# Inverse deviations as exp(-ln(x)/2) from one ScalarE table set, in an eight-core token, attention and mixture-of-experts kernel

### What does this kernel compute?

```python
def _layernorm(x, axis=-1, eps=1e-05):
    m = jnp.mean(x, axis=axis, keepdims=True)
    v = jnp.var(x, axis=axis, keepdims=True)
    return (x - m) / jnp.sqrt(v + eps)
...
h = _L0_tok_ref(x, Wq, Wk)            # 4 layers of one-head causal attention
h = h + _L0_attn_ref(_layernorm(h))   # 16 heads, 2 key heads, width 32, rope
h = h + _L0_ffn_ref(_layernorm(h))    # the block below
...
def rmsnorm(h, w, eps=1e-06):
    var = jnp.mean(h * h, axis=-1, keepdims=True)
    return w * (h * jax.lax.rsqrt(var + eps))
...
h = rmsnorm(x, ln1_w); q = rmsnorm(h @ wq, qnorm_w); k = rmsnorm(h @ wk, knorm_w); v = h @ wv
x1 = x + attention(rope(q), rope(k), v) @ wo        # 16 heads, 4 key heads, width 128
t = rmsnorm(x1, ln2_w)
sig = sigmoid(t @ router_w)                         # 8 experts, the top 2 by sig + bias
moe = sum over experts of combine * ((silu(t @ wg) * (t @ wu)) @ wd)
return x1 + moe
```

### What was edited?

Sqrt on ScalarE followed by a reciprocal on VectorE becomes Ln on ScalarE followed by Exp with scale -0.5 on ScalarE. One set that holds both functions is loaded at the start. In the experts the set of Silu, that of Ln and Exp, and that of Silu again are loaded by hand. The factors' reciprocal becomes a copy. The other places (norm of queries, moments) change in the same way as the one of the keys below. The functions of the change:

```diff
+LN_AND_EXP = "natural_log_exp_and_others"
...
         @block.scalar
         def _(act):
+            act.preload_act_table_set(LN_AND_EXP)
             act.wait_ge(w_in[0], 16)
...
-            dve.wait_ge(moments.std_ok, 1)
-            dve.reciprocal(rstd[:], moments.std[:]).then_inc(rstd_ok, 1)
-            dve.wait_ge(rstd_ok, 1)
+            dve.wait_ge(moments.rstd_ok, 1)
...
-    def deviate(self, act, eps, eps_ok):
+    def invert(self, act, eps, eps_ok):
 
         act.wait_ge(self.ok, QT)
         act.wait_ge(eps_ok, 2)
-        act.activation(self.std[:], self.mv[:, :, 1], ACT.Sqrt, bias=eps).then_inc(self.std_ok, 1)
+        act.activation(self.log[:], self.mv[:, :, 1], ACT.Ln, bias=eps).then_inc(self.log_ok, 1)
+        act.wait_ge(self.log_ok, 1)
+        act.activation(self.rstd[:], self.log[:], ACT.Exp, scale=-0.5).then_inc(self.rstd_ok, 1)
...
                     act.wait_ge(squared, 2)
-                    act.activation(xstd[:], ratio[:], ACT.Sqrt, bias=eps[:, 1:2]).then_inc(xstd_ok, 1)
+                    act.activation(xlog[:], ratio[:], ACT.Ln, bias=eps[:, 1:2]).then_inc(x_log, 1)
+                    act.wait_ge(x_log, 1)
+                    act.activation(xinv[:], xlog[:], ACT.Exp, scale=-0.5).then_inc(x_inv, 1)
 
                     act.wait_ge(x_ok, SLOTS)
...
-                    act.activation(kstd[:, one], ssk[:, one], ACT.Sqrt, bias=eps[:, 1:2], scale=few[:, SLOTS + n, OF_KEYS:OF_KEYS + 1]).then_inc(k_std, 1)
+                    act.activation(klog[:, one], ssk[:, one], ACT.Ln, bias=eps[:, 1:2], scale=few[:, SLOTS + n, OF_KEYS:OF_KEYS + 1]).then_inc(k_log, 1)
+                    act.wait_ge(k_log, n + 1)
+                    act.activation(kroot[:, one], klog[:, one], ACT.Exp, scale=-0.5).then_inc(k_root, 1)
...
-                dve.wait_ge(moments.std_ok, 1)
-                dve.reciprocal(all_of(RSTD), moments.std[:]).then_inc(few_ok, 1)
+                dve.wait_ge(moments.rstd_ok, 1)
+                dve.tensor_copy(all_of(RSTD), moments.rstd[:]).then_inc(few_ok, 1)
                 dve.wait_ge(few_ok, 2)
                 dve.tensor_tensor(ratio[:], moments.mv[:, :, 1], all_of(RSTD), ALU.mult).then_inc(squared, 1)
                 dve.wait_ge(squared, 1)
                 dve.tensor_tensor(ratio[:], ratio[:], all_of(RSTD), ALU.mult).then_inc(squared, 1)
-                dve.wait_ge(xstd_ok, 1)
-                dve.reciprocal(xinv[:], xstd[:]).then_inc(few_ok, 1)
+                dve.wait_ge(x_inv, 1)
+                dve.tensor_tensor(all_of(FACTOR), all_of(RSTD), xinv[:], ALU.mult).then_inc(few_ok, 1)
                 dve.wait_ge(few_ok, 3)
-                dve.tensor_tensor(all_of(FACTOR), all_of(RSTD), xinv[:], ALU.mult).then_inc(few_ok, 1)
-                dve.wait_ge(few_ok, 4)
                 for i, (to, count) in enumerate(((OF_QUERIES, NQ), (OF_KEYS, NK))):
                     dve.scalar_tensor_tensor(out=all_of(to), in0=all_of(FACTOR), scalar=1.0 / count, in1=all_of(FACTOR), op0=ALU.mult, op1=ALU.mult).then_inc(few_ok, 1)
-                dve.wait_ge(few_ok, 6)
+                dve.wait_ge(few_ok, 5)
...
-                    dve.wait_ge(k_std, n + 1)
-                    dve.reciprocal(kinv[:, one], kstd[:, one]).then_inc(k_inv, 1)
-                    dve.wait_ge(k_inv, 2 * n + 1)
-                    dve.tensor_tensor(kinv[:, one], kinv[:, one], few[:, SLOTS + n, FACTOR:FACTOR + 1], ALU.mult).then_inc(k_inv, 1)
-                    dve.wait_ge(k_inv, 2 * n + 2)
+                    dve.wait_ge(k_root, n + 1)
+                    dve.tensor_tensor(kinv[:, one], kroot[:, one], few[:, SLOTS + n, FACTOR:FACTOR + 1], ALU.mult).then_inc(k_inv, 1)
+                    dve.wait_ge(k_inv, n + 1)
...
-            act.activation(ew.std[:], ew.ssx[:], ACT.Sqrt, bias=eps[:, 1:2], scale=1.0 / D).then_inc(ew.std_ok, 1)
+            act.activation(ew.log[:], ew.ssx[:], ACT.Ln, bias=eps[:, 1:2], scale=1.0 / D).then_inc(ew.log_ok, 1)
+            act.wait_ge(ew.log_ok, 1)
+            act.activation(ew.rstd[:], ew.log[:], ACT.Exp, scale=-0.5).then_inc(ew.rstd_ok, 1)
...
             for e in range(E):
+                if e < 2:
+                    act.preload_act_table(ACT.Silu)
                 act.wait_ge(g_done, e + 1)
...
                 if e == 0:
+                    act.preload_act_table_set(LN_AND_EXP)
                     act.wait_ge(l_done, 1)
                     act.activation(grow[:].rearrange("p t e -> p (t e)"), L_bank[:, 0:T * E], ACT.Exp, scale=-1.0).then_inc(grown, 1)
...
-            dve.wait_ge(ew.std_ok, 1)
-            dve.reciprocal(rstd[:], ew.std[:]).then_inc(inverted, 1)
-            dve.wait_ge(inverted, 1)
+            dve.wait_ge(ew.rstd_ok, 1)
```

More of the change, by code:

```diff
@@ L334, in _ @@
             slots(slot)
-            moments.deviate(act, eps[:, 0:1], eps_ok)
+            moments.invert(act, eps[:, 0:1], eps_ok)
         @block.vector
@@ L464, in attention_stage @@
         mv = moments.mv
-        rstd = m.sb("rstd", [P, QT])
+        rstd = moments.rstd
         X_bank, Q_bank, Y_bank = m.bank("X_bank"), first.Q_bank, first.Y_bank
@@ L472, in attention_stage @@
         O_bank = m.bank("O_bank")
-        rstd_ok, centred = m.sem("rstd_ok"), m.sem("centred")
+        centred = m.sem("centred")
         x_done, x_hi, x_lo, proj_done = m.sem("x_done"), m.sem("x_hi"), m.sem("x_lo"), first.proj_done
@@ L707, in _ @@
             slots(slot, project)
-            moments_out.deviate(act, eps[:, 0:1], eps_ok)
+            moments_out.invert(act, eps[:, 0:1], eps_ok)
         @block.vector
         def _(dve):
-            dve.wait_ge(moments.std_ok, 1)
-            dve.reciprocal(rstd[:], moments.std[:]).then_inc(rstd_ok, 1)
-            dve.wait_ge(rstd_ok, 1)
+            dve.wait_ge(moments.rstd_ok, 1)
             def project(j, step, i):
@@ L791, in __init__ @@
         m = Stage(nc, ctx, stage)
-        self.stat, self.mv, self.std = m.sb("stat", [P, QT, 6]), m.sb("mv", [P, QT, 2]), m.sb("std", [P, QT])
-        self.stat_ok, self.ok, self.std_ok = m.sem("stat_ok"), m.sem("ok"), m.sem("std_ok")
+        self.stat, self.mv, self.log, self.rstd = m.sb("stat", [P, QT, 6]), m.sb("mv", [P, QT, 2]), m.sb("log", [P, QT]), m.sb("rstd", [P, QT])
+        self.stat_ok, self.ok, self.log_ok, self.rstd_ok = m.sem("stat_ok"), m.sem("ok"), m.sem("log_ok"), m.sem("rstd_ok")
     def take(self, dve, H, j):
@@ L913, in block_project @@
         k_square, q_square = m.sb("k_square", [P, D]), m.sb("q_square", [P, D])
-        ratio, xstd, xinv = (m.sb(x, [P, QT]) for x in ("ratio", "xstd", "xinv"))
+        ratio, xlog, xinv = (m.sb(x, [P, QT]) for x in ("ratio", "xlog", "xinv"))
         few = m.sb("few", [P, SLOTS + QT, 5])
         MEAN, RSTD, FACTOR, OF_QUERIES, OF_KEYS = range(5)
-        ssk, kstd, kinv = (m.sb(x, [P, QT]) for x in ("ssk", "kstd", "kinv"))
-        ssq, ssqs, qstd, qinv = m.sb("ssq", [P, SLOTS, QUERIES]), m.sb("ssqs", [P, SLOTS]), m.sb("qstd", [P, SLOTS]), m.sb("qinv", [P, SLOTS])
+        ssk, klog, kroot, kinv = (m.sb(x, [P, QT]) for x in ("ssk", "klog", "kroot", "kinv"))
+        ssq = m.sb("ssq", [P, SLOTS, QUERIES])
+        ssqs, qlog, qroot, qinv = (m.sb(x, [P, SLOTS]) for x in ("ssqs", "qlog", "qroot", "qinv"))
         X_bank = [m.bank(f"X_bank{i}") for i in range(2)]
         banks = [m.bank(f"bank{i}") for i in range(BANKS)]
-        ln1_in, tabs_in, few_ok, squared, xstd_ok = (m.sem(x) for x in ("ln1_in", "tabs_in", "few_ok", "squared", "xstd_ok"))
+        ln1_in, tabs_in, few_ok, squared, x_log, x_inv = (m.sem(x) for x in ("ln1_in", "tabs_in", "few_ok", "squared", "x_log", "x_inv"))
         part, chosen, normed, x_ok = (m.sem(x) for x in ("part", "chosen", "normed", "x_ok"))
@@ L928, in block_project @@
         k_done, v_done, v_hi, v_lo = m.sem("k_done"), m.sem("v_done"), m.sem("v_hi"), m.sem("v_lo")
-        k_sum, k_std, k_inv, k_left = m.sem("k_sum"), m.sem("k_std"), m.sem("k_inv"), m.sem("k_left")
-        q_done, q_sum, q_sums, q_std, q_inv, q_left = (m.sem(x) for x in ("q_done", "q_sum", "q_sums", "q_std", "q_inv", "q_left"))
+        k_sum, k_log, k_root, k_inv, k_left = m.sem("k_sum"), m.sem("k_log"), m.sem("k_root"), m.sem("k_inv"), m.sem("k_left")
+        q_done, q_sum, q_sums, q_log, q_root, q_inv, q_left = (m.sem(x) for x in ("q_done", "q_sum", "q_sums", "q_log", "q_root", "q_inv", "q_left"))
         turned, cosed, roped = m.sem("turned"), m.sem("cosed"), m.sem("roped")
@@ L1083, in _ @@
                     act.wait_ge(q_sums, n + 1)
-                    act.activation(qstd[:, one], ssqs[:, one], ACT.Sqrt, bias=eps[:, 1:2], scale=few[:, n, OF_QUERIES:OF_QUERIES + 1]).then_inc(q_std, 1)
+                    act.activation(qlog[:, one], ssqs[:, one], ACT.Ln, bias=eps[:, 1:2], scale=few[:, n, OF_QUERIES:OF_QUERIES + 1]).then_inc(q_log, 1)
+                    act.wait_ge(q_log, n + 1)
+                    act.activation(qroot[:, one], qlog[:, one], ACT.Exp, scale=-0.5).then_inc(q_root, 1)
         @block.vector
@@ L1166, in _ @@
```

(12 more changed lines are left out.)

### What does the profiler show before the change?

One profiled execution on the slowest core, in us unless ns is written; L12 is line 12 of the kernel. 1 busy time (PEld: TensorE's weight loads), 2 busy tenths in 40 slices (PEclk: granted clock), 3 DMA queues, 4 the chain that ended last, 5 costly groups with the idle time before them and its releaser, 6 DMA issues. The chain is left out here.

```text
span 481.6 us, 7380 instructions; the slowest of 8 cores (474.6 to 481.6 us)
## 1 busy us (share of the span) xinstructions
PE 389.1 (81%) x2496; PEld 328.5 (68%) x2496; DVE 291.3 (60%) x688; ACT 238.0 (49%) x547; POOL 164.8 (34%) x108
## 2 busy tenths in 40 slices
PE   0799999767487789896199996678799968989995
PEld 0688989656375666665177884566687748989993
DVE  2465655634746778782556675798877635942422
ACT  2277775413656576963023443867455433463510
POOL 1255672001334243333003221395300000778750
PEclk9999999997778998998689999779899997899998
DMA  7910000008700000000610000690000009764001
GB/s 217 296 32 1 1 1 0 1 0 262 264 1 1 2 1 0 3 1 1 147 49 1 1 2 0 181 307 19 1 1 2 0 13 271 270 204 162 1 0 44
DMA packets 25060, 33.29 MB, mean 69 GB/s; under 512 B 4672, under 2 KB 15168, under 8 KB 24896
## 3 DMA queue, kind: packets, MB, share of 16 engines
q1 hardware_dynamic: 25024, 32.83, 22.6%
HBM read 32.30 MB, written 0.52 MB: 68 GB/s over the span
## 5 line engine op out<-in xcount | busy, mean ns | idle before, releaser
L757 DVE CUSTOM_DVE_ANT_0 at_Pr<-at_S_bank,all_mask 128x128 f32<-128x128 f32 (+3 forms) x64 | 30.7, 488 | 28.9 <-PE at_S_bank L609 28.7
L1477 POOL TENSOR_TENSOR ew_Wd_l<-ew_Wd_in,ew_Wd_h 128x1024 fp32r<-128x1024 f32 x8 | 19.9, 2487 | 69.0 <-ACT ew_Wd_h L1467 69.0
L886 POOL TENSOR_TENSOR bw_W_l<-bw_W_in,bw_W_h 128x1024 fp32r<-128x1024 f32 x12 | 28.5, 2374 | 41.6 <-DVE bw_W_h L882 41.6
L699 ACT ACTIVATE at_Pr<-at_Pr,at_least 128x128 f32<-128x128 f32 (+3 forms) x64 | 36.0, 562 | 8.8 <-DVE at_least L757 8.4
L1472 POOL TENSOR_TENSOR ew_W_l<-ew_W_in,ew_W_h 128x2048 fp32r<-128x2048 f32 x7 | 32.4, 4624 | 13.7 <-ACT ew_W_h L1462 13.7
L165 POOL TENSOR_TENSOR tok_E_l<-all_H,tok_E_h 128x512 fp32r<-128x512 f32 x16 | 21.3, 1333 | 45.2 <-ACT tok_E_h L325 24.6
L1346 ACT ACTIVATE ba_Pr<-ba_Pr,ba_least 128x256 f32<-128x256 f32 (+1 forms) x32 | 19.7, 617 | 26.6 <-DVE ba_least L1382 26.4
L615 PE MATMUL at_T_bank<-all_ident,at_Pr 128*128 128x128 f32 x160 | 29.5, 286 | 1.9 <-ACT at_Pr L699 1.2
L1388 DVE TENSOR_SCALAR ba_Pr<-ba_Pr,ba_rden 128x256 f32<-128x256 f32 (+1 forms) x32 | 28.9, 904 | 0.0
L70 PE MATMUL bp_bank<-bw_W_h,bp_XT_l 128*128 128x512 f32 x64 | 26.4, 413 | 0.6 <-DVE bp_XT_l L1147 0.6
L1304 PE MATMUL ba_T_bank<-all_ident,ba_Pr 128*128 128x128 f32 x96 | 17.2, 290 | 11.7 <-DVE ba_PT_l L1392 11.4
(11 more groups left out here) (269 smaller groups left out, 1360.1 us busy)
## 6 DMA issues: line engine op xcount, KB each, us to landing
bw_W_in<-in_blk_w SPq DMA_DIRECT2D x6, 1024.0 KB, 15.0
bw_W_in<-in_blk_wo SPq DMA_DIRECT2D x8, 512.0 KB, 10.0
ew_W_in<-in_wg SPq DMA_DIRECT2D x8, 512.0 KB, 7.2
ew_W_in<-in_wu SPq DMA_DIRECT2D x8, 512.0 KB, 8.5
ew_Wd_in<-in_wd SPq DMA_DIRECT2D x8, 512.0 KB, 8.3
tok_W_in<-in_tok_w SPq DMA_DIRECT2D x1, 1536.0 KB, 13.4
aw_W_in<-in_attn_w SPq DMA_DIRECT2D x1, 1280.0 KB, 17.9
bp_norm<-in_blk_norm SPq DMA_DIRECT2D x1, 1280.0 KB, 8.4
```

The lines of the kernel that those rows point to most:

```text
L699: act.activation(Pr[s % NP][:, 0:n], Pr[s % NP][:, 0:n], ACT.Exp, bias=least[:, one], scale=-1.0, accum_out=den[:, j % 2, h:h + 1])\
L757: dve.tensor_tensor_reduce(out=Pr[s % NP][:, 0:n], in0=S_bank[s % 2][:, 0:n], in1=mask[:, SEQ - n:SEQ], scale=-SCALE, scalar=-MASKED, op0= ...
L886: pool.tensor_tensor(self.piece(self.W_l, i), self.piece(self.W_in, i), self.piece(self.W_h, i).bitcast(F32), ALU.subtract).then_inc(self. ...
```

### What were the times without the change?

| what | value |
|---|---|
| median of 3 runs | 483.13 us (483.13 to 484.29) |
| the profiled execution | 483.46 us, span of its slowest core 481.6 us |
| spans of the 8 cores | 474.6 to 481.6 us |
| granted TensorE clock | 0.921 to 0.936 |
| busy, slowest core | PE 389.1, PEld 328.5, DVE 291.3, ACT 238.0, POOL 164.8 us |
| table loads (ACT_TABLE_LOAD) | 9, each 1283 ns: L288, L805 twice, L699, L1346, L1371, L1602, L1596 twice |
| chain that ended last | ends in the experts; its longest piece is DMA ew_Wd_in<-in_wd, 2% of the span |

### What happened to the run time?

Faster: a run takes 0.78% less time than it did.

The kernel after takes 480.56 us in the median of 14 runs, the kernel before 484.04 us beside it. The ratio of the two is 0.9922, with a 95% interval of 0.9900 to 0.9943: 3.8 us faster, 2.8 to 4.8. In a few executions of either kernel four cores run at a lower clock (one of after took 514.19 us); the medians hold all runs and the ratios leave such executions out, so a comparison goes by the ratio.

What follows compares the result with a forecast made beforehand. It took short serial pieces at stage edges as the bound, not ScalarE's busy time (238 of 481.6 us). Terms -0.9 - 1.0 + 0.1 + 0.3 = -1.5 us gave 481.6 us, range 479.7 to 484.0.

Steps and rivals of the forecast that it cites:

- Three of the removed loads give nothing: Ends of token layers and attention, and ahead of the block's attention: loads lie in idle time, removal gains nothing.
- The load ahead of the attention's first Exp is exposed: Attention's first softmax: TensorE idles 1.21 us for its result; 0.9 us of gain should last through the stage.
- The granted clock is a risk: Shifted start may lower the mean clock, growing TensorE's busy time about 2.1 us; slower by over 0.3%: chance 0.11.
- the named 0.005: Supposed loss from the mean granted clock of 0.921 if the shifted start costs clock; part of the 485 us case.
- the row it rested on: Profile row at the attention's first softmax: TensorE idle 1.21 us for the result, basis of the 0.9 us gain.
- At the end of the block's attention 1.28 us go, 0.3 us come, and a reciprocal goes: Last sum of squares to block's end: load and 0.17 us reciprocal go, activation comes; experts' weight transfers 1.0 us earlier.
- The longer chains of activations: Extra activation 0.3 us at two earlier stage ends, first regaining 0.2; about 0.1 us each at factors and query/key norms.

### Why the time fell by more than twice the forecast

The main cause is one table load, that of Exp's set ahead of the first softmax of the attention. It stood in the path of every engine for 1.28 us, and with it TensorE spent 23.9 us of the rest of that stage at half clock, without it 17.1 us (medians of 8 cores). The kernel before, with that load alone moved to the start of the attention, where ScalarE idles, ran at 0.9921 of its time; the whole change ran at 0.9922. The kernel after, with a load put back at that one place, ran at 0.9991.

The forecast was 481.6 us (479.7 to 484.0), 1.5 us faster. The direction was right and the range held the time, 480.56 us; the gain, 3.8 us by the ratio, was 2.5 times as large. That the time itself came within 1.0 us of the forecast is in part luck: the kernel before took 484.04 us in 14 runs, 0.9 us more than the 483.13 us from which the forecast was reckoned. Point by point:

- *Three of the removed loads give nothing (end of the token layers, end of the attention, start of the block's attention).* Right. Behind the first two ScalarE still waited 4.64 and 6.32 us. With both exposed loads put back and these three still gone, the ratio is 1.0007, and between the kernels before and after, from the projections' first Square to the first Exp of the block's attention it went only from 55.45 to 55.3 us.
- *The load ahead of the attention's first Exp is exposed, and 0.9 us of its 1.28 should last.* The place was right, and this is the step that failed by its size. The first Exp came 1.4 us earlier after the moments (15.2 to 13.8 us), nothing of that was lost later, and from the first Exp to the stage's last moments it was another 2.2 us (110.2 to 108.0 us): 3.6 us where 0.9 were put down. The second part is the granted clock: low time in that stretch fell from 23.9 to 17.1 us in the medians. That is 6.8 us less. At half clock 6.8 us hold the work of 3.4 at full clock, so by this estimate up to 3.4 us were to be had, and 2.2 came. Two places show it. From the 41st to the 49th Exp, where a low stretch of 3.4 us begins near 180 us on most cores, it is 12.4 to 12.5 us with it and 11.4 us without. In the tail, where nothing but the last tile's projection runs, its 12 matmuls keep TensorE busy 4.45 us with a low stretch and 3.02 us without; they start 0.43 us apart at the half level and 0.23 us apart at the full one. Two cores of the kernel before had neither late stretch and took 108.7 and 108.6 us, still 0.7 and 0.6 us more than the 108.0 us of after. There 0.6 us were lost by the ninth Exp, which came 7.9 us after the first, and 7.25 us after it on all cores of the kernel after; on these two a low stretch began 0.2 to 0.4 us behind the first Exp.
- *The granted clock is a risk, and one towards slower.* It moved by more than the named 0.005 the other way: 0.88 or 0.89 in the attention on six of eight cores before, 0.91 or 0.92 on all after. One execution's mean over the whole kernel rose from 0.921 to 0.928 on the slowest core. The forecast let the clock only give back a gain, although the row it rested on was TensorE waiting.
- *At the end of the block's attention 1.28 us go, 0.3 us come, and a reciprocal goes: 1.0 us off the experts' transfers.* Right in the trace: it went from 2.65 to 1.61 us from the last Square to the first transfer, which is 1.04 us. The block's attention took 1.5 us less in the medians, and 1.3 us less on the shortest core of each kernel. With that load put back alone, the stage grew by 1.2 us and the kernel took 481.38 us: 0.8 us more by the medians, 1.2 by the ratios. In whole times this piece cannot be told from nothing: the kernel that kept this load and moved the other was as fast as the kernel after (480.62 and 480.56 us).
- *The longer chains of activations cost 0.1 us each at the norms, 0.1 and 0.3 us at two stage ends.* Too high at two places, by little. At the first stage's end, from the activation on the moments to the next stage's first cast, the slowest cores took 2.65 us before and 2.67 us after, where 0.1 us was put down. At the second, from that activation to the next stage's first transfer, it went from 0.56 to 0.81 us, as forecast, but by the projections' first Square only 0.12 us of it was left in the medians. At the norm of the queries the timelines of ScalarE and VectorE, before and then after, show that the swap is nearly even:

```profile
256.38 0.39 ACT L1084 ACTIVATE bp_qstd<-bp_ssqs,all_eps,bp_few 128x1 f32<-128x1 f32 x1 [0.82 <-DVE bp_ssqs L1166]
256.80 0.17 DVE L1168 RECIPROCAL bp_qinv<-bp_qstd 128x1 f32<-128x1 f32 x1 [0.46 <-ACT bp_qstd L1084]
257.00 0.16 DVE L1170 TENSOR_TENSOR bp_qinv<-bp_qinv,bp_few 128x1 f32<-128x1 f32 x1
```

```profile
253.03 0.39 ACT L1093 ACTIVATE bp_qlog<-bp_ssqs,all_eps,bp_few 128x1 f32<-128x1 f32 x1 [0.82 <-DVE bp_ssqs L1173]
253.45 0.20 ACT L1095 ACTIVATE bp_qroot<-bp_qlog 128x1 f32<-128x1 f32 x1
253.69 0.16 DVE L1175 TENSOR_TENSOR bp_qinv<-bp_qroot,bp_few 128x1 f32<-128x1 f32 x1 [0.69 <-ACT bp_qroot L1095]
```

From the start of the first activation to the product it is 0.62 us before and 0.66 us after. The Exp, which takes neither a bias nor a scale from a tile, costs 0.20 us, less than the 0.30 us of the Sqrt with its bias from a tile, from which the forecast took it.

The stage terms add up to 5.1 us (1.4, 2.2 and 1.5), the runs to 3.8. The terms are medians of one execution each, and the time is that of the slowest of eight cores in each run; the spans of the two profiled executions differ by 4.6 us.

What stays open is why a start 1.3 us later makes the clock fall again 59 us later, although TensorE was busy for the same 1.21 of 3.1 us ahead of it in either kernel. The five profiled executions with the late start have that stretch on six or seven of eight cores, the three with the early start on none, one and three; so the start decides how often, not whether.

The clock records of all 64 cores of these eight executions show what the cores that have it share. Each core has one long low stretch (10.2 us or more) that ends at 136 to 143 us. On the 36 cores with a later low stretch at 177 to 181 us it ends 17.9 to 19.0 us behind the first Exp, on the 28 without it 19.1 to 21.3 us. Counted from the activation on the moments, it ends at 33.5 us in the median both before and after: in the medians this change of the clock stayed in place, and the first Exp moved by 1.4 us against it. This order was found in the traces afterwards, and the gap between the two groups is only 0.1 us; no run set it on purpose. Other delays than that of one load were not tried.

### What carries over to other kernels?

Count a table load by what waits behind it: of nine loads of 1.28 us two lay in the path, and moving one of these into idle time gave all that a rewrite of six norms gave in whole times (0.9921 and 0.9922). Such a load goes where ScalarE waits anyway. Here that was behind the meeting of the engines, at the start of the stage that uses it; as the last instruction of the stage ahead it delayed all engines and gave nothing (0.9999). A wait of TensorE that is taken away should be priced with the granted clock of the rest of that stage, in both directions: here the rest of the stage gave 2.2 us, and the wait itself 1.4.

### What did the runs show of the hardware?

- The Trainium skill, "ScalarE: Activation LUTs", section "What ACT_TABLE_LOAD costs", gives 1283 ns for the load and about 1380 ns more for a drain, 2.66 us for a switch of sets. The 1283 ns agree with every load here. The drain does not appear: before, the last cast ahead of the attention's first Exp ended at 119.48 us (its row stands below), the load ran from 119.49 us, and the Exp started at 120.79 us, 1.31 us in all. The measurement decides for this kernel.

```profile
118.89 0.58 ACT L680 CAST at_Q_s<-at_X_bank 128x512 fp32r<-128x512 f32 x1 [0.81 <-PE at_X_bank L600]
```

- Loading the set that is already active costs the full 1.28 us as well (120.23 to 121.51 us in the kernel with one load put back).
- The Trainium skill, "ScalarE: Activation LUTs", section "Table sets: the hidden batching unit", says that Ln and Exp lie in one set. The trace agrees: the profile after has no load between the start and the experts.
- A low-clock stretch of 3.4 us can come on some cores and stay away on others in one execution of one program, and cost 2.5 us of stage time with the one that follows it in the tail (110.5 against 108.0 us, the kernel with the load back at the block's end).
